# Graph layer with top-25 neighbours: a rank product moved behind the second group, row gathers moved behind the residual

## The edit

On GpSimd the rows are gathered 7, 7, 6, 3, 2 instead of 6, 6, 6, 3, 4 over the first five tiles; from the second tile on, the residual of the tile before comes ahead of them. On TensorE the first half of the rank product stands behind the tile's second group instead of ahead of it. On ScalarE, at the start, two small tables are converted ahead of the first mask.

```diff
-            GATHERS = (0, 6, 12, 18, 21, K)
+            GATHERS = (0, 7, 14, 20, 23, K)
...
                 for s in range(1, NT):
-                    if s < len(GATHERS):
-                        gather0(i, q, s)
                     if s > 1:
                         if s == 2 and not (isinstance(i, int) and i == 0):
                             wait(s_store[q], 16 * i)
                         residual(i, q, s - 1)
-                    elif not is_first(i, q):
+                    if s < len(GATHERS):
+                        gather0(i, q, s)
+                    if s == 1 and not is_first(i, q):
                         residual(pi, pq, 0)
                         residual(pi, pq, MT)
...
-            make_mask(0, 0, 1)
             act.wait_ge(s_ptab, 5)
             nc.scalar.activation(ident_bf[:, :], ident[:, :], ACT.Copy).then_inc(s_tab2, 1)
             nc.scalar.activation(rank_bf[:, :], rank_of[:, :], ACT.Copy).then_inc(s_tab2, 1)
+            make_mask(0, 0, 1)
...
+                    pick_group(i, q, s, 1)
                     if to_rank and not late:
                         rank_product(*to_rank, 0)
-                    pick_group(i, q, s, 1)
                     pick_group(i, q, s, 2)
```

## What the kernel has to compute

```python
mask = A != 0
scores = jnp.where(mask, -jnp.arange(N), -inf)
vals, idx = jax.lax.top_k(scores, 25)             # the 25 neighbours of lowest index
feats = jax.vmap(lambda x, i: x[i])(X, idx)       # their feature rows
feats = jnp.where((vals > -inf)[..., None], feats, -inf)
agg = feats.max(axis=2)
agg = jnp.where((mask.sum(-1) <= 25)[..., None], jnp.maximum(agg, 0.0), agg)
out = relu(concatenate([X, agg], -1) @ W + b)
return layernorm(x + out, axis=-1)
```

## Baseline

| | |
|---|---|
| median of 3 runs | 664.78 us (658.3 to 665.27) |
| profiled execution | 660.65 us, span 658.9 us, granted TensorE clock 0.916 |
| TensorE matmuls | 525.2 us busy (80%) |
| VectorE | 496.5 us (75%) |
| ScalarE | 399.0 us (61%) |
| GpSimd | 308.8 us (47%), of it 196.5 us in 200 gathers |
| GpSimd waiting for relu | 218.8 us |
| TensorE in 40 slices of the span, busy tenths | 3778789849987698868988599985997689984993 |

### One profiled run, no edit

One profiled execution on the slowest core, in us unless ns is written; L12 is line 12 of the kernel. 1 busy time (PEld: TensorE's weight loads), 2 busy tenths in 40 slices (PEclk: granted clock), 3 DMA queues, 4 the chain that ended last, 5 costly groups with the idle time before them and its releaser, 6 DMA issues.

```text
span 658.9 us, 14027 instructions
## 1 busy us (share of the span) xinstructions
PE 525.2 (80%) x4542; PEld 357.2 (54%) x4600; DVE 496.5 (75%) x1100; ACT 399.0 (61%) x762; POOL 308.8 (47%) x512
## 2 busy tenths in 40 slices
PE   3778789849987698868988599985997689984993
PEld 2355567617654376535755367562765447652762
DVE  4777689748985589946987379984898559992795
ACT  6723567428953398537883278842984458841664
POOL 4554255545455263572552725554635626455320
PEclk9999889969998599988998889997999969997897
DMA  7852265525463154752453434651566523111002
GB/s 244 206 153 79 69 114 134 150 48 111 114 169 110 37 129 113 168 125 67 114 135 104 124 64 114 160 157 47 119 106 169 132 50 68 38 39 42 15 18 65
DMA packets 84455, 69.52 MB, mean 106 GB/s; under 512 B 56291, under 2 KB 72934, under 8 KB 84326
## 3 DMA queue, kind: packets, MB, share of 16 engines
q1 hardware_dynamic: 77926, 54.93, 34.4%
q0 software_dynamic: 6400, 13.12, 7.6%
HBM read 50.99 MB, written 4.19 MB: 84 GB/s over the span
## 4 chain that ended last, share of the span: by engine, by line
PE 36%; DVE 30%; issue 14%; DVEq 7%; another core or an unknown queue 6%; ACT 5%; DMA 1%; POOL 0%; SPq 0%; ACTq 0%; POOLq 0%
PE pair L1184 30%; DVE part L866 15%; DVE hot L861 4%; DVEq L974 4%; DVE hot_high L861 1%; PE p_V L1224 1%; DVEq L1120 1%; DMA adj_sb<-in_adj 1%; PE misc L1178 1%; PE misc L1230 1%; DVEq L1055 1%; DVE g_feat L982 1%; PE misc L1233 1%; ACT mask L658 1%
## 5 line engine op out<-in xcount | busy, mean ns | idle before, releaser
L1184 PE MATMUL pair<-hot,x_part 128*128 128x128 bf16 (+3 forms) x3120 | 429.4, 287 | 55.7 <-DVE part L866 24.6
L866 DVE TENSOR_REDUCE part<-pair 128x128 f32<-128x1024 f32 (+1 forms) x256 | 279.8, 1101 | 132.6 <-PE pair L1184 69.6
L1184 PEld LDWEIGHTS pair<-hot,x_part 128*128 128x128 bf16 x3120 | 247.0, 100 | 180.1 <-issue 65.9
L509 POOL DMA_INDIRECT g_feat<-in_x,g_idx x200 | 196.5, 983 | 96.2 <-issue 85.0
L590 POOL TENSOR_TENSOR y_sb<-relu_sb,x_sb 128x128 f32<-128x128 f32 x64 | 32.0, 501 | 219.2 <-ACT relu_sb L719 218.8
L665 ACT ACTIVATE V<-p_V 128x512 bf16<-128x512 f32 x98 | 57.7, 589 | 86.6 <-remote 74.0
L693 ACT ACTIVATE hot<-V,first_bias 128x1024 bf16<-128x1024 bf16 x56 | 64.0, 1143 | 72.1 <-remote 53.1
L861 DVE TENSOR_SCALAR hot<-V 128x1024 bf16<-128x1024 bf16 x224 | 79.3, 375 | 0.0
L708 ACT ACTIVATE hot<-distance,one 128x1024 bf16<-128x1024 bf16 x56 | 64.0, 1142 | 0.2
L701 ACT ACTIVATE distance<-V,second_bias 128x1024 bf16<-128x1024 bf16 x56 | 63.7, 1137 | 0.0
L658 ACT ACTIVATE mask<-adj_sb 128x1024 bf16<-128x1024 uint32 x56 | 58.8, 1050 | 6.2 <-DMA adj_sb<-in_adj 6.1
(11 more groups left out here) (108 smaller groups left out, 445.2 us busy)
## 6 DMA issues: line engine op xcount, KB each, us to landing
adj_sb<-in_adj SPq DMA_DIRECT2D x56, 512.0 KB
g_adj<-in_adj SPq DMA_DIRECT2D x8, 512.0 KB
x_sb<-in_x SPq DMA_DIRECT2D x8, 512.0 KB
out<-y_sb SPq DMA_DIRECT2D x7, 512.0 KB
g_feat<-in_x,g_idx POOLq DMA_INDIRECT x200
maskT<-mask SPq DMA_TRANSPOSE x49
out<-y_sb SPq DMA_DIRECT2D x1, 256.0 KB
w_sb<-in_W SPq DMA_DIRECT2D x1, 128.0 KB, 6.5
```

The lines of the kernel that those rows point to most:

```text
L509: pool.indirect_dma_start(out=g_feat[w][:, k, :], out_offset=None, in_=x_rows, in_offset=bass.IndirectOffsetOnAxis(ap=g_idx[w][:, k:k + 1] ...
L866: dve.tensor_reduce(part[:, par(q, s), :, p], slots_of(q, s, p).rearrange("f k i -> f i k"), AX.X, ALU.max).then_inc(s_used, 1)
L1184: last = pe.matmul(dst, x_part[:, q, part_no, kb], one_hot, start=(first and part_no == 0), stop=(final and part_no == PARTS - 1))
```

## Measured

Change in run time: +1.7%.

The changed kernel takes 676.76 us (median of 10 runs, 666.09 to 684.85), the kernel before 662.52 us (654.69 to 665.27): slower, with a ratio of 1.0168, 95% interval [1.0102, 1.0233]. The ratio leaves disturbed runs out, so it lies a little under that of the medians, 1.021.

A forecast was written before the change was run, and what follows sets the result against it. The prediction took TensorE, with VectorE behind it, as the bound, except in one hole per batch. From 664.8 us it took 30 for parting the gathers and 2 for the rest: 633 us, between 606 and 657 us.

The forecast's parts named there:

- the hole: Around twelve successive gathers, seven later batches: TensorE about 7 us idle, about 2 us slow clock; 63 us in all.
- the price of a run of six or seven: Parted gathers: 3 us per seven, 1 to 2 us per six; 4.5 us saved in seven batches, some 30 us.
- The side named for the other outcome: Hole belongs to its instruction-stream place, not run length; later rank product delays ScalarE's copies 0.1 us a tile: 668 us.

The follow-up runs named there:

- the longest execution: The profiled execution of the changed kernel, nothing put back: 694.47 us, longer than all of its 10 measured runs (666.09 to 684.85 us).

## Looking back

### Why the prediction was wrong

**The main cause.** Between tiles 1 and 3 of the later batches, where TensorE always has work, each gather of 128 rows costs about 1 us, in runs of twelve, of seven or of six alike. So putting the residual between the runs saves nothing there, and it moves other gathers to worse places: of the 11.2 us lost in the execution of 671.89 us (changed kernel, its start put back), 7.0 us are the first batch's, whose second run leaves a time in which TensorE waited anyway. With nothing changed but that order, the kernel before goes from 658.92 to 682.34 us (1.0301 [1.0207, 1.0396]); without any gathers the kernel before and the changed one take 535.48 and 534.99 us. So GpSimd's order makes the loss, and it makes it through the gathers.

**Right: the hole is the gathers'.** The hole of about 10 us per batch, in which TensorE waits for nothing but issue, was read as the price of the gathers and not of that place in TensorE's instructions. With the gathers replaced by fills, the stretch from tile 1 to tile 2 falls from 20.32 to 8.72 us, TensorE is busy 8.72 of 8.80 us in it in the fourth batch, and its clock is granted in full, where the hole had 0.69. Both the idle time and the slow clock after it were put down rightly; the sum was too small. A later batch was priced at 10.5 us (9 for the hole, 1.5 for the run ahead of it), and takes 77.4 us with its gathers and 61.3 us without: 16.1 us, in all 123 us of the kernel.

**Wrong: the price of a run of six or seven.** This is the step that failed. The prediction took the hole for the price of a long unbroken run, priced runs of seven, seven and six at 3, 3 and 1 to 2 us, and expected 4.5 us a batch back. (These terms make 7 to 8 us and not the 6 us that its sum used; with them 3 us a batch would have come back, and 642 us out.) From tile 1 to tile 3 a batch takes 17.87 us without gathers. The kernel before, with twelve in a row, takes 30.55 us: 12.7 us, or 1.06 us per gather. With seven and six, parted by the residual, it takes 30.1 to 32.0 us, the means of four profiles: 12.2 to 14.2 us for thirteen, or 0.94 to 1.09 us per gather. With six and six, parted (only the order changed) it is 29.31 us: 11.4 us, or 0.95. So parting the run gives back nothing that stands out of the spread of single batches, and a whole batch pays 16.3 us for its gathers in the changed kernel with its start put back, against 16.1 us before. Beneath seven gathers TensorE's matmuls waited 5.27 us for issue in one piece.

What the price left out is when TensorE stops: not with the first gather of a run, but some us later, and until after the last one (in the fourth batch 7.5 us after the start of the first of twelve and until 2.7 us after the end of the last; in the changed kernel 4.6 us after the start of the first of seven, with records again 1.4 us after the end of the last). A run of six or seven takes 7 to 9 us, long enough for a hole of its own. The four gathers around tiles 4 and 5 of the kernel before cost nothing that shows: that stretch takes 7.20 us with them and without. Whether runs of three or four throughout would be cheaper wasn't tried, and why TensorE stops when it does stays open.

**Where the wrong price came from.** In the first batch six gathers stood alone, and TensorE was busy 6.75 of 9.00 us there at full clock; this was taken for nearly free. But that window, from 59.00 to 68.00 us, ends before the cost does. The same stretch of the kernel before, cut where TensorE stops, and what follows:

```profile
core 0: us, PE busy (x) PEld busy (x) DVE busy (x) ACT busy (x) POOL busy (x), PEclk, DMA share, GB/s
59.00:66.30 7.30, 6.75 (x56) 4.05 (x54) 5.27 (x15) 2.79 (x3) 4.96 (x6) 1.00 0.37 95
66.30:70.50 4.20, 1.20 (x15) 0.97 (x16) 1.77 (x5) 1.85 (x3) 0.73 (x1) 0.99 0.11 31
70.50:79.40 8.90, 8.57 (x74) 5.89 (x74) 5.55 (x17) 4.63 (x7) 3.30 (x4) 0.81 0.44 113
```

TensorE is busy 1.20 of 4.20 us from 66.30 us on, around the end of the last gather at 67.03 us, and then runs at a clock of 0.81. From tile 2 to tile 3 of the first batch the kernel before takes 14.5 us, without gathers 9.2 us. Those six cost 5.3 us.

**Missed: what the new order takes away.** In the first batch the kernel before gathers the second tile's six rows between 45.04 and 52.2 us, around tile 1's extra level, in which TensorE waits for VectorE (3.08 and 1.81 us), and they cost little. Behind the residual they wait for tile 1's relu (20.37 us in the profile after, until 61.67 us) and then run beside tile 2's groups. That batch goes from 70.5 to 77.5 us, and to 85.4 us in the longest execution. With the old order in the first batch alone it is 71.5 us. The same gate makes the rows of the fourth run late: with only the order changed the stretch from tile 4 to tile 5 grows from 7.20 to 10.88 us, and in the fourth batch VectorE waits 3.36 us there for gathered rows, which it never did before. The changed counts (three and two there) leave it at 8.02 us, but put a seventh gather ahead of tile 1's end, where the stretch from tile 7 to tile 1 grows from 13.15 to 14.10 us. In the execution with the start put back (671.89 us, 11.2 us more than the profiled one of the kernel before) the first batch holds 7.0 us of the loss, the last 2.9 us, and the middle six together 1 us: what they gain between tiles 1 and 4 they give back ahead of tile 5 and tile 1. In the longest execution (694.47 us) the middle six lose 2.6 us each.

**The rank product.** Expected was a gain of 0 to 4 us, from a stall of 0.43 us behind ScalarE's copy in some tiles. The stall did go: in the groups of instructions the product's matmuls waited 8.8 us for V before and 0.0 us after. But with GpSimd left as it was, the moved rank product and the reordered start alone, the kernel takes 669.01 instead of 658.42 us (1.0157 [1.0081, 1.0233]). Without gathers the two kernels are equally fast, so this too hangs on the gathers; 1.85 us a batch of it lies between tiles 4 and 5. Why four gathers there were free before and are not with the product behind the second group wasn't isolated. The two parts don't add either: 10.6 us for the rank product and 23 us for GpSimd's order and counts alone, 14 us together (19 us with the start put back).

**The side named for the other outcome.** The way to a slower kernel that the prediction named, at 668 us, was a hole that belongs to that place in TensorE's instructions and not to the run's length, so that the seven gathers behind the residual fall into it just the same. Half of it came true: the length made no difference between twelve and seven and six, and the seven do meet a hole. But the place alone makes none: without gathers there is no hole. What the first batch loses was not named.

### What to carry to other kernels

Price a suspected cost by taking it away, and compare the same stretch with and without it; a busy share held against a worse stretch says little, and a window that ends with the suspected work misses what shows behind it. Work on one engine that holds another up costs by what it runs beside: moving it behind a signal that comes out of the busy engine's own progress pins it to that engine's work, and loses the idle stretches that it had fallen into by itself. When an interaction of this size (here a fifth of the kernel) stands between two engines, small moves on either change the time by more than what they save.

### What the runs showed of the hardware that was not expected

- In runs of six, seven or twelve between tiles 1 and 3 a gather of 128 rows issued by GpSimd costs TensorE 0.94 to 1.09 us, of the 1.28 us that GpSimd takes over it (983 ns and 0.30 us of issue); the 200 of them cost 123 of 658.42 us. The four around tiles 4 and 5 cost nothing that shows (7.20 us with and without). TensorE stops 4.6 to 7.5 us after a run has started, in the two runs of the fourth batch that are shown, and the profile mostly gives only "issue" for it. What it does wait for stays open.
- Bytes don't matter: with an eighth of them (1.65 instead of 13.12 MB) the kernel took 655.61 us against 658.92 us, and a gather's mean was 978 ns against 983. The Trainium skill, page "Perfetto Trace Analysis", section "DMA Instruction — SWDGE (GPSIMD)", says that the profiler's end of such a transfer is when the descriptors have been generated, not when the data have moved. The unchanged duration agrees.
- With the gathers gone the mean granted clock went from 0.916 (the profile of before) to 0.993, and TensorE no longer falls idle between tiles 1 and 3: before, the hole had 0.69 and the 10.50 us behind it 0.81, a mixture of the two levels of 1.2 and 2.4 GHz.
